# A seventh weight chunk of each expert multiplied in two parts

## The edit

Chunk 6 of every expert becomes a split chunk. Its high part is a ScalarE copy as for the others. Its rest is computed by GpSimd (`seventh`), and not by VectorE: for experts 0 to 5 at the head of GpSimd's list, for expert 6 behind the YL gathers, for expert 7 behind the YH gathers. VectorE splits one more group of Gelu rows per expert, so GEH and GEL grow from 8 to 12 slices. In the diff below the hunks stand in the order of the kernel: layout and numbering, GpSimd, ScalarE (its Gelu and its list), VectorE (its list), TensorE (`down`), the counts. The orders of ScalarE's and VectorE's calls are arranged anew, and at the end the counts wait for other chunks.

```diff
-        GEH = at("GEH", [128, 8, CS], f32r, after("GT"))
-        GEL = at("GEL", [128, 8, CS], f32r, after("GEH"))
+        GEH = at("GEH", [128, 12, CS], f32r, after("GT"))
+        GEL = at("GEL", [128, 12, CS], f32r, after("GEH"))
...
-            return m % 8 < 6
+            return m % 8 < 7
...
-            return 6 * (m // 8) + m % 8
+            return 7 * (m // 8) + m % 8
...
-            return 8 * (i // 6) + i % 6
+            return 8 * (i // 7) + i % 7
...
+            def seventh(e):
+                m = 8 * e + 6
+                raw, lo, hi = moe_raw(m), LW[slot_of(N_MOE + m)], HW[nth(m) % 4]
+                for h in range(2):
+                    c = slice(1024 * h, 1024 * h + 1024)
+                    q.wait_ge(*w_hi.of(m, h))
+                    q.tt(lo[:, c], raw[:, c], hi[:, c].bitcast(f32), ALU.subtract).then_inc(*ln_pow.up("seventh", m, h))
+
+            for e in range(6):
+                seventh(e)
...
                 q.gather(YL[:, t, :], yrow, IL[:, t:t + 1]).then_inc(s_rows, 16)
+            seventh(6)
...
                 q.gather(YH[:, t, :], yrow, IH[:, t:t + 1]).then_inc(s_back, 16)
+            seventh(7)
...
+                elif e and c == 0:
+                    q.wait_ge(*gelu_v.of(e - 1, 2, "lo"))
                 elif e:
-                    q.wait_ge(*w_used.of(8 * e - 2 + c))
+                    q.wait_ge(*w_used.of(8 * e - 1))
...
-                n = 6 * e
+                n = 7 * e
...
                 up(e, 3)
-                if e == NE - 1:
-                    a_counts(q)
                 gelu(e, 2)
                 weights(n + 7)
                 gelu(e, 3)
+                if e == NE - 1:
+                    a_counts(q)
                 weights(n + 8)
+                weights(n + 9)
                 if e + 1 < NE:
                     dispatch(e + 1)
                     gathered_T(e + 1)
-                weights(n + 9)
+                weights(n + 10)
                 scale(e)
...
                 gelu(e, 1)
                 if e == 0:
                     rank_tiles(2, (0, 1))
-                weights(n + 6)
                 if e + 2 < NE:
                     rank_tiles(e + 2, (2, 3))
+                if e == NE - 1:
+                    combine(NE - 2)
+                gelu(e, 2)
                 weights(n + 7)
...
                 weights(n + 8)
                 if e + 1 < NE:
                     dispatch(e + 1)
+                weights(n + 9)
+                if e + 1 < NE:
                     gathered_T(e + 1)
-                weights(n + 9)
+                weights(n + 10)
                 if e == NE - 1:
-                    combine(NE - 2)
                     degrees()
                     back_low()
-                    v_counts(q)
+                    v_counts(q, range(4))
                     back_high()
+                    v_counts(q, (4,))
                 scale(e)
...
-                    q.wait_ge(*w_lo.of(m, 1))
+                    q.wait_ge(*(ln_pow.of("seventh", m, 1) if c == 2 else w_lo.of(m, 1)))
...
         def a_counts(q):
-            q.wait_ge(*w_used.of(chunk(6 * NE - 3)))
+            q.wait_ge(*w_used.of(chunk(7 * NE - 3)))
...
-        def v_counts(q):
-            for m in range(T5):
-                q.wait_ge(*w_used.of(chunk(6 * NE - (2 if m < 4 else 1))))
+        def v_counts(q, ms):
+            for m in ms:
+                q.wait_ge(*w_used.of(chunk(7 * NE - (2 if m < 4 else 1))))
```

## The program it belongs to

```python
cap = int(1.2 * 625 / 8)                      # 93 rows per expert
sel_w, sel_idx = top_k(wm.T, cap)             # for each of 8 experts
xg = xf[sel_idx]                              # (8, 93, 512)
h = gelu(einsum('ecd,edh->ech', xg, w1) + b1) # w1: (8, 512, 2048)
out = einsum('ech,ehd->ecd', h, w2) + b2      # w2: (8, 2048, 512)
of = zeros.at[sel_idx].add(out * sel_w)
```

## Where the time went without the edit

| what | before |
|---|---|
| time, median of 3 runs | 2108.6 us (2107.4 to 2110.8) |
| profiled execution, its span | 2108.51 us, 2106.8 us |
| TensorE busy over the span | 2070.9 us (98%) |
| VectorE, ScalarE, GpSimd busy | 1481.7 us, 1128.0 us, 875.7 us |
| first product of expert 0, of expert 7 | at 182.63 us, at 378.36 us |
| ScalarE copy to HW, 128x1024 | 1074 ns each |
| VectorE rest to LW, 128x1024 | 1219 ns each |
| VectorE GEH and GEL, 128x376 | 353 and 550 ns each |
| GpSimd subtraction WS, 128x512 (attention block) | 1297 ns each |
| GpSimd issues the YL gathers, the YH gathers | 357.67 to 365.71 us, 381.82 to 390.00 us |
| DMA share in 266 to 294 us, in 378 to 406 us | 0.92, 1.06 |

### Profiler output for the unedited kernel

One profiled execution on the slowest core, in us unless ns is written; L12 is line 12 of the kernel. 1 busy time (PEld: TensorE's weight loads), 2 busy tenths in 40 slices (PEclk: granted clock), 3 DMA queues, 4 the chain that ended last, 5 costly groups with the idle time before them and its releaser, 6 DMA issues.

```text
span 2106.8 us, 35900 instructions
## 1 busy us (share of the span) xinstructions
PE 2070.9 (98%) x13293; PEld 1940.8 (92%) x13293; DVE 1481.7 (70%) x3062; ACT 1128.0 (54%) x3017; POOL 875.7 (42%) x706
## 2 busy tenths in 40 slices
PE   8998999998999999999999999999999999999998
PEld 7976666697899999999999999999999999999997
DVE  8769887743567776667777777666777777766676
ACT  4566676524555555455555555545555555554464
POOL 0010001201545555445555555544555555554461
PEclk9999999999999999999999999999999999999999
DMA  4204998900212221111111222112111122211110
GB/s 140 96 14 155 331 340 292 316 35 9 85 64 91 93 73 65 65 65 64 65 65 65 90 93 74 65 64 65 65 65 65 65 87 92 78 65 65 61 46 25
DMA packets 89161, 201.15 MB, mean 95 GB/s; under 512 B 8196, under 2 KB 12580, under 8 KB 88985
## 3 DMA queue, kind: packets, MB, share of 16 engines
q1 hardware_dynamic: 86746, 196.28, 27.2%
q0 software_dynamic: 2240, 2.57, 0.5%
HBM read 196.31 MB, written 2.51 MB: 94 GB/s over the span
## 4 chain that ended last, share of the span: by engine, by line
PE 94%; DVE 3%; ACT 1%; DMA 0%; issue 0%; POOL 0%; SPq 0%; DVEq 0%; POOLq 0%
PE PS L54 85%; PE PS L53 6%; PE PS L57 4%; DMA X<-in_x 0%; DVE SM L107 0%; POOL SM L60 0%; DVE JU L76 0%; DVE OHsx L68 0%; ACT mU L88 0%; DVE ACC L60 0%; DVE SM L68 0%; DVE OHdx L69 0%; DVE X L75 0%; ACT XFH L88 0%; DVE EE L60 0%
## 5 line engine op out<-in xcount | busy, mean ns | idle before, releaser
L54 PE MATMUL PS<-ZH,WS 128*128 128x314 f32 x4096 | 948.2, 312 | 0.0
L54 PEld LDWEIGHTS PS<-ZH,WS 128*128 128x128 f32 x4096 | 693.7, 189 | 0.0
L54 PE MATMUL PS<-ZL,WS 128*128 128x314 f32 x2048 | 627.0, 306 | 0.0
L60 DVE TENSOR_TENSOR ACC<-ACC,PS 128x314 f32<-128x314 f32 x1008 | 475.9, 477 | 196.9 <-PE PS L54 187.0
L54 PEld LDWEIGHTS PS<-ZL,WS 128*128 128x128 f32 x2048 | 388.5, 190 | 0.0
L60 POOL TENSOR_TENSOR WS<-RAW,WS 128x512 fp32r<-128x512 f32 x256 | 326.5, 1297 | 116.9 <-ACT WS L88 116.9
L60 POOL TENSOR_TENSOR ZS<-ZS,ZQ 128x628 f32<-128x628 f32 x128 | 198.4, 1550 | 236.1 <-ACT ZQ L88 236.1
L60 POOL TENSOR_TENSOR ML<-MF,MH 128x400 fp32r<-128x400 f32 x124 | 130.4, 1052 | 349.2 <-ACT MH L88 349.2
L88 ACT ACTIVATE ZH<-PS,g1T 128x628 fp32r<-128x628 f32 x128 | 100.6, 786 | 318.9 <-PE PS L54 318.9
L88 ACT ACTIVATE EE<-EE,SM 125x100 f32<-125x100 f32 x640 | 233.1, 376 | 1.2 <-DVE SM L68 1.2
L88 ACT ACTIVATE MF<-PS 128x400 f32<-128x400 f32 x128 | 64.7, 506 | 304.6 <-PE PS L53 304.5
(11 more groups left out here) (359 smaller groups left out, 3541.3 us busy)
## 6 DMA issues: line engine op xcount, KB each, us to landing
RAW<-in_L_ffn_wz_w SPq DMA_DIRECT2D x66, 1024.0 KB, 6.1
RAW<-in_L_ffn_w SPq DMA_DIRECT2D x64, 1024.0 KB, 6.3
RAW<-in_L_ffn_Wq_w SPq DMA_DIRECT2D x32, 1024.0 KB, 8.4
CB<-c_rows SPq DMA_DIRECT2D x32, 195.3 KB
RAW<-in_L_gnn_W SPq DMA_DIRECT2D x4, 1024.0 KB, 16.6
RAW<-in_L_ffn_Wkv_w SPq DMA_DIRECT2D x4, 1024.0 KB, 14.4
RAW<-in_L_ffn_Wk_T SPq DMA_DIRECT2D x2, 1024.0 KB, 17.0
WB<-w_rows SPq DMA_DIRECT2D x6, 273.4 KB
```

The source lines that it names most:

```text
L54: return self.q.matmul(o, l, r, start=start, stop=stop)
L60: return Nothing() if self.q is None else self.q.tensor_tensor(out=o, in0=a, in1=b, op=op)
```

## On the chip

Change in run time: +1.1%.

The changed kernel takes 2130.6 us (median of 4 runs, 2125.5 to 2138.5) against 2108.4 us of the kernel before (4 runs): a ratio of 1.0108, 95% interval 1.0091 to 1.0126. It is some 22 us slower, where 3.8 us faster was forecast. The profiled execution took 2125.5 us with a span of 2123.7 us and was the shortest of the four (the longest two had mean granted clocks of 0.989 and 0.986 against its 0.993), so its trace shows the small end of the loss.

A forecast was written before the change was run, and what follows sets the result against it. TensorE, busy for all 28.00 us of the expert-stage window, was taken as the bound, so only fewer TensorE microseconds would help. Sum: 2108.6 - 5.3 + 0.2 + 1.3 = 2104.8 us, range 2102.8 to 2109.0.

The forecast's parts named there:

- the gain on TensorE: Expert stage: one chunk in each of eight experts converted to split, 8 x 0.66 = 5.3 us less on the path.
- What it adds lies beside the path: Expert stage: added ScalarE, VectorE and GpSimd work fits beside TensorE; ScalarE near 21.0 of 27.3 us, VectorE 23.2, GpSimd 5.2.
- its fit before the third down product: Each expert: GpSimd's 5.2 us fit between ScalarE's copy (10 to 12 us in) and that product (20.6); expert 6 loses 0 to 0.5.
- The rival: Experts 1 to 5: GpSimd's subtractions hold up VectorE's 5.2 us per expert, VectorE needs 28.4; near 2112 us; slower: chance 0.11.
- the tail: End of expert 7: the counts' low-part slice (0.74 us) stands behind the adding of YH; about 1.5 us is lost.

## Review

### Why the prediction was wrong

**The main cause.** On GpSimd two subtractions of 1024 columns (2.4 to 3.0 us each in all experts but the first) in each expert held back VectorE's instructions. In experts 1 to 4 these were VectorE's cast and subtraction that split the second of an expert's four groups of Gelu rows (the second Gelu row, for short), 2.56 and 2.58 us long instead of 0.35 and 0.55. TensorE's second down product needs that Gelu row and waited 2.2 us for it in each of the four; in expert 0 it waited 0.95 and 0.81 us for Gelu rows, in expert 5 3.7 us. With GpSimd's instructions cut from 1024 to 32 columns, and the lists, the waits and the number of products left as they are in the change, the kernel took 2104.8 instead of 2130.6 us; the kernel before with two such subtractions on scratch, for which nobody waits, took 2129.1 instead of 2107.8 us.

The Trainium skill states this in "SBUF — State Buffer", section "Who interferes with whom": VectorE's second pair of ports is GpSimd's only one; a cast can run in a 2-port mode, and then whoever issues first has the pair for the whole instruction while the other is blocked; a VectorE instruction with two SBUF inputs contends with a GpSimd instruction that reads SBUF. The traces agree: the cast was held for 2.2 us, and so were the subtraction with two SBUF inputs (2.58 instead of 0.55 us) and the ranking (2.91 instead of 0.88 us). The five additions to X with one input in PSUM, running at 412.65 us beside GpSimd's subtractions (411.81 to 416.56 us), took 3.08 us as before. GpSimd was held too where VectorE had begun first: in expert 3 its first subtraction started during a ranking instruction that had 0.7 us left, and took 3.01 us, where 2.40 us was enough in expert 5.

**It could be read in the trace of the kernel before.** Behind the experts VectorE has 128 operations EE<-EE,SM with two SBUF inputs, and GpSimd is busy there. Four of them took 0.68 us; most took 1.22 us and ended 0.5 us behind GpSimd's subtraction:

```profile
546.91 0.68 DVE L60 TENSOR_TENSOR EE<-EE,SM 125x500 f32<-125x500 f32 x1
...
1018.62 1.22 DVE L60 TENSOR_TENSOR EE<-EE,SM 125x500 f32<-125x500 f32 x1
```

```profile
1016.76 2.55 POOL L60 TENSOR_TENSOR WS<-RAW,WS 128x512 fp32r<-128x512 f32 x2 [0.53 <-ACT WS L88]
```

From 630 to 1800 us of that trace TensorE had no idle time, so these holds cost nothing.

**Right: the gain on TensorE.** The prediction took 0.66 us per expert for three float32r products in the place of one float32 product. With GpSimd's subtractions cut to 32 columns the experts followed each other at 27.2 us, against 27.9 before.

**Wrong: "What it adds lies beside the path."** This step failed. The prediction put the price of the added work on ScalarE, VectorE and GpSimd at nothing but 1.5 us at the end, by sums of busy time: VectorE 23.2 of 27.3 us, GpSimd 5.2 us of work in a gap that was long enough. It took the two engines as independent. But what counts is what VectorE runs while GpSimd works. GpSimd starts when ScalarE has copied chunk 6, directly behind the second Gelu row, which is just when VectorE comes to cast that row; and TensorE asks for it about 2 us after VectorE would be done. The duration itself was about right (5.2 us forecast for the pair, 4.7 to 5.4 us measured outside expert 0), and so was its fit before the third down product: TensorE waited 0.5 us for it in expert 6 alone, for which 0 to 0.5 us were forecast.

**The rival was named and priced too low.** As its strongest way to be slower the prediction said that GpSimd holds up VectorE for 5.2 us per expert, and gave 2112 us. It looked for the price in VectorE's total (28.4 us per expert) and in experts 1 to 5. The hold was 4.2 us per expert, but inside the chain to a product with 2 us of slack, so that 2.2 us reached TensorE in each of experts 1 to 4 at once (29.5 us for expert 1, whose clock did not fall). In expert 5 it was not the Gelu row that was held but two small placement operations ahead of it (of 125x5, 2.3 us each instead of some 0.2), and TensorE waited 3.7 us. In expert 6 one subtraction of VectorE took 5.4 us instead of 1.2.

**Missing: the clock.** The sum had no term for what comes behind a stall. In three experts of the profiled run, at stalls of 2.2, 2.2 and 3.7 us, the granted clock was 0.50 (1.2 GHz) for 3.4, 3.4 and 6.8 us. With nine matmuls that nobody reads put before the second down product in experts 1 to 6 the kernel took 2122.3 instead of 2130.6 us. The spread of the changed kernel's runs fits it: the run at 2125.5 us had a mean clock of 0.993 and the one at 2138.5 us 0.986, and 0.7% of 2130 us are 15 us, against the 13 us between them.

**Right in kind: the tail.** The prediction gave 1.5 us back at the end, because a slice of the counts' low part stands behind the adding of YH. With GpSimd's subtractions cut to 32 columns TensorE waited 1.83 us there instead of 0.65 us, so 1.2 us. In the changed kernel it was 0.5 us. The 2104.8 us of the kernel with 32 columns is the forecast to the digit, which is in part luck: it was 3.0 us under its own runs of the kernel before (2107.8 us), where 3.8 us was forecast.

**Could it be saved by placing?** With GpSimd's subtractions made to wait for the second Gelu row the kernel took 2130.0 us: the ranking and the cast of the third Gelu row were held instead, and XGL, the low part of the next expert's rows, came 2.0 us late for its first product. With the subtractions on VectorE it took 2111.7 us, 3.9 us over before. VectorE's list had about 2.2 us of slack up to XGL by the first of these two traces, and neither 4.2 us of hold nor 2.4 us of work went in without a loss.

### What to carry to other kernels

An idle GpSimd is not free capacity beside a busy VectorE. Before work is moved there, list what VectorE runs in the stretch where GpSimd will work, add up to a whole GpSimd instruction to each cast or two-input SBUF instruction that starts inside it, and follow that delay to the next wait of the bound engine. And when a bound engine gets a recurring stall of 2 us, count the slower clock behind it as well: here it added about half as much again, with a wide margin (8 us, uncertain by some 5, on 14).

### What the runs showed of the hardware

- Two GpSimd instructions back to back did not always shut VectorE out until both had ended. In experts 0 to 5 an instruction of VectorE passed between them; in expert 6 one subtraction of VectorE was held through both (5.36 us). Why it went one way or the other was not tried.
- GpSimd's subtraction of 1024 columns took 2.38 to 2.40 us as the first of its pair in experts 5 to 7, 3.0 us in experts 1 to 4, where it began during a ranking instruction of VectorE, and 4.17 us in expert 0, where it began during two subtractions of VectorE.
- The hold did not follow the size of VectorE's instruction: an operation of 125x5 values took 2.29 us, one of 128x376 2.58 us.
- Stalls of the same length did not always lower the clock. In the profiled run 2.2 us of idle time in expert 2 were followed by 0.50 up to 266.4 us, while the same 2.2 us in expert 3 were followed by 1.00.
